# A written call order for each engine at the layer ends of a two-layer graph attention kernel

### What is the reference?

```python
for i in range(2):
    h = layer_norm(x, ln1_g[i], ln1_b[i])
    xl = (h @ Wl[i] + bl[i]).reshape(n, 2, 128)
    xr = (h @ Wr[i] + br[i]).reshape(n, 2, 128)
    e = leaky_relu(xl[src] + xr[dst], 0.2)
    score = einsum('ehd,hd->eh', e, att[i])
    smax = segment_max(score, dst)
    ex = exp(score - smax[dst])
    alpha = ex / (segment_sum(ex, dst)[dst] + 1e-16)
    g = segment_sum(xl[src] * alpha[..., None], dst).reshape(n, 256) + gat_b[i]
    x = x + (g @ proj_W[i] + proj_b[i])
    h = layer_norm(x, ln2_g[i], ln2_b[i])
    x = x + (gelu(h @ W1[i] + b1[i]) @ W2[i] + b2[i])
return layernorm(x0 + x)
```

### What was edited?

From step NO-6 (`DRAIN`) on, the loop over steps is replaced by a list of calls for each engine, the same functions as in the loop. T0 to T4 are the last five tiles. The gelu of T1 stands behind the last exponential, and T2 to T4 behind it. The last tiles get PSUM banks and output buffers of their own; the next layer's projection of a tile is made as two matmuls of 256 columns; gelu and the MLP's first matmuls signal per 128 columns. The table arithmetic, and the two bias additions of T2 to T4, go from VectorE to GpSimd, which also restarts the tables for the next layer; `begin_layer` is gone. Store addresses of T1 to T4 are loaded into registers together, ahead of the stores.

```diff
         for layer in range(L):
-            if layer > 0:
-                scratch(begin_layer, st, layer)
             with nc.Fori(0, n_pass) as _:
                 scratch(edge_pass, wts, st, layer)
...
+    T0, T1, T2, T3, T4 = range(NT - 5, NT)
+    DRAIN = NO - 6
+    def alt(t):
+        return {T2: ps[3], T3: ps[4], T4: ps[5]}.get(t, bank(t))
+    def slot(t):
+        return {T3: 2, T4: 3}.get(t, t % 2)
...
         # gpsimd, behind the gathers
+            bias_residual(T2)
+            next_places(pool)
+            bias_residual(T3)
+            if not last:
+                restart_places(pool)
+            bias_residual(T4)
+            pool.wait_ge(added, NO)
+            next_window(pool)
+            if not last:
+                restart_window(pool)
+            bias_middle(T2)
+            next_tables(pool)
+            bias_middle(T3)
+            bias_middle(T4)
+            pool.wait_ge(staged, NT)
+            link(pool, pool.tensor_copy(s["tab_s"][:, :], tf[:, :]))
...
+            pool.wait_ge(listed, 1)
+            set_dests(pool, s, layer, moved, tables_moved)
...
         # sync, last layer
+                old_rows(T3)
+                to1, to2, to3, to4 = [places_of(t) for t in (T1, T2, T3, T4)]
+                sp.sem_inc(listed)
+                old_rows(T4)
+                first_rows(T3)
+                store_out(T1, to1)
+                first_rows(T4)
+                store_out(T2, to2)
+                store_out(T3, to3)
+                store_out(T4, to4)
...
+            def project_right(t):
+                pe.wait_ge(h1_ready, t + 1)
+                pe.matmul(alt(t)[:, HD:2 * HD], h1[slot(t)][:, :], wn["wlr"][:, HD:2 * HD], start=True, stop=True
+                          ).then_inc(next_right, 1)
+            def project_left(t):
+                pe.matmul(bank(t)[:, 0:HD], h1[slot(t)][:, :], wn["wlr"][:, 0:HD], start=True, stop=True
+                          ).then_inc(next_left, 1)
...
         # tensor
-            for i in range(NO - 1, END):
...
+            widen(T1)
+            score(NO - 3)
+            project(NU - 3)
+            project(NU - 2)
+            turn(NO - 5)
+            turn_sums(T2)
+            project(NU - 1)
+            score(NO - 2)
+            score(NO - 1)
+            turn(NO - 4)
+            total(NO - 5)
+            total(NO - 4)
+            project_sums(T2)
+            turn(NO - 3)
+            total(NO - 3)
+            turn(NO - 2)
+            total(NO - 2)
+            turn(NO - 1)
+            total(NO - 1)
+            combine(T3, 0)
+            combine(T3, 1)
+            combine(T4, 0)
+            combine(T4, 1)
+            turn_sums(T3)
+            narrow(T1)
+            turn_sums(T4)
+            project_sums(T3)
+            project_sums(T4)
+            turn_second(T2)
+            widen(T2)
+            turn_second(T3)
+            turn_second(T4)
+            if not last:
+                turn_first(T1)
+            narrow(T2)
+            widen(T3)
+            widen(T4)
+            if not last:
+                project_right(T1)
+            narrow(T3)
+            narrow(T4)
...
         # scalar
+            weigh(NO - 4)
+            exponent(NO - 3)
+            weigh(NO - 3)
+            exponent(NO - 2)
+            exponent(NO - 1)
+            weigh(NO - 2)
+            weigh(NO - 1)
+            act.activation(spare[:, 0:1], s["eps_t"][:, 0:1], ACT.Gelu_apprx_tanh)
+            stage(T3, at_T3)
+            stage(T4, at_T4)
+            gelu(T1)
+            act.activation(spare[:, 1:2], s["eps_t"][:, 0:1], ACT.Sqrt)
+            bias_sums(T3)
+            deviation2(T2)
+            bias_sums(T4)
+            deviation1(T1)
+            deviation2(T3)
+            scale_second(T2)
+            deviation2(T4)
+            act.activation(spare[:, 2:3], s["eps_t"][:, 0:1], ACT.Gelu_apprx_tanh)
+            gelu(T2)
+            scale_second(T3)
+            scale_second(T4)
+            if not last:
+                scale_first(T1)
+            gelu(T3)
+            gelu(T4)
+            act.activation(spare[:, 3:4], s["eps_t"][:, 0:1], ACT.Sqrt)
...
         # vector
+            accumulate(NO - 2)
+            accumulate(NO - 1)
+            divide_sums(T3)
+            divide_sums(T4)
+            add_second(T1)
+            moments_first(T1)
+            normal_second(T2)
+            add_first(T3)
+            moments_second(T3)
+            add_first(T4)
+            moments_second(T4)
...
-                if i == node_step(NT - 1) + 4:
-                    next_pass()
-                if i == node_step(NT - 1) + 5:
-                    tables_moved = next_tables()
```

More of the change, by code:

```diff
@@ L713, in reset_state, with reset_tables @@
     pool.wait_ge(state, 6)
[L716 removed]
+def reset_tables(v, s, state, moved):
     v.memset(s["fresh"][:, 0:1], TOP).then_inc(moved, 1)
@@ L723, in reset_tables @@
     v.wait_ge(state, 6)
[L724 to L738, removed]
+    return 5
 def make_dests(v, s, layer, moved, n):
@@ L887, in edge_pass @@
     tf = sb("tf", [1, NT + 1], F32)
+    over = sb("over", [P, 1], F32)
+    on = sb("on", [P, 1], F32)
+    back = sb("back", [P, 1], F32)
     nm, acc = s["nm"], s["acc"]
@@ L909, in edge_pass @@
     ge = two("ge", [MLP // P, P])
-    x2 = two("x2", [D])
-    xn1 = two("xn1", [D])
+    x2 = [sb(f"x2{i}", [P, D], F32) for i in range(4)]
+    xn1 = [sb(f"xn1{i}", [P, D], F32) for i in range(4)]
     if last:
@@ L914, in edge_pass @@
     else:
-        h1 = two("h1", [P])
-        row = two("row", [H, RC])
+        h1 = [sb(f"h1{i}", [P, P], F32) for i in range(4)]
+        row = [sb(f"row{i}", [P, H, RC], F32) for i in range(4)]
         dots = sb("dots", [P, H, D], F32)
[L918 to L922, removed]
+        xrf = [sb(f"xrf{i}", [P, HD], F32) for i in range(4)]
+        rest = [sb(f"rest{i}", [P, HD], F32) for i in range(4)]
+        split = [sb(f"split{i}", [P, 3, HD], BF16) for i in range(4)]
+    CH = MLP // P
     def scores(g):
@@ L942, in col1 @@
     def col1(t):
-        return 3 if t % 2 == 0 else 1
+        return 4 if t == NT - 1 else 3 if t % 2 == 0 else 1
     def nodes(i, at):
-        return [t for t in range(NT) if node_step(t) + at - (2 if at >= 12 and t >= NT - 2 else 0) == i]
+        return [t for t in range(NT) if node_step(t) + at == i]
     def place(u):
@@ L999, in _ @@
             ranges(1)
-            for i in range(END):
+            for i in range(DRAIN):
                 for u in range((i + 4) * M, (i + 5) * M):
@@ L1015, in _ @@
                     for t in nodes(i, 13):
[L1016 to L1024, removed]
+                        store_out(t, places_of(t))
@@ L1038, in _ @@
[L1038 to L1041, removed]
+                        store_split(t, place_of(t))
+            rels(NU - 3)
+            ranges(NO - 4)
+            if last:
+                store_out(T0, places_of(T0))
@@ new lines, in _ @@
+                for t in nodes(i, 0):
+                    combine(t, 1)
+                for t in nodes(i, 1):
+                    turn_sums(t)
+                for t in nodes(i, 2):
+                    project_sums(t)
+                for t in nodes(i, 6):
+                    widen(t)
+                if not last:
+                    for t in nodes(i, 14):
+                        project_right(t)
+                        project_left(t)
+            score(NO - 7)
+            turn(NO - 10)
@@ new lines, in _ @@
+            if not last:
+                turn_first(T0)
+            turn_second(T1)
+            total(NO - 11)
+            if not last:
+                project_right(T0)
+                project_left(T0)
+            turn(NO - 9)
+            project(NU - 11)
+            project(NU - 10)
+            total(NO - 10)
+            turn(NO - 8)
+            score(NO - 6)
+            total(NO - 9)
+            project(NU - 9)
+            project(NU - 8)
+            total(NO - 8)
+            combine(T2, 0)
@@ new lines, in gelu, with scale_first @@
+            def gelu(t):
+                hold(act, down_ready, t - 1)
+                for c in range(CH):
+                    up = bank(t) if c < CH // 2 else alt(t)
+                    act.wait_ge(up_ready, CH * t + (CH // 2 if t >= T2 and c < CH // 2 else CH))
+                    act.activation(ge[t % 2][:, c, :], up[:, c * P:c * P + P], ACT.Gelu_apprx_tanh,
+                                   bias=w["b1_col"][:, c:c + 1]).then_inc(gelu_ready, 1)
+            def scale_first(t):
+                act.wait_ge(xn1_turned, t + 1)
+                if t < T3:
+                    hold(act, next_left, t - 1)
+                act.activation(h1[slot(t)][:, :], bank(t)[:, 0:P], ACT.Identity, bias=wn["gcol"][:, 1:2],
+                               scale=wn["gcol"][:, 0:1]).then_inc(h1_ready, 1)
@@ new lines, in first_part, with second_part @@
+            def first_part(t):
+                act.wait_ge(xrf_ready, t + 1)
+                if t < T3:
```

(172 more changed lines are left out.)

764 lines of the change are left out of this document (424 added, 340 removed).

### What did one profiled run look like?

One profiled execution on the slowest core, in us unless ns is written; L12 is line 12 of the kernel. 1 busy time (PEld: TensorE's weight loads), 2 busy tenths in 40 slices (PEclk: granted clock), 3 DMA queues, 4 the chain that ended last, 5 costly groups with the idle time before them and its releaser, 6 DMA issues. The chain is left out here.

```text
span 2745.3 us, 67356 instructions
## 1 busy us (share of the span) xinstructions
PE 1943.9 (71%) x19783; PEld 1424.0 (52%) x19783; DVE 1234.8 (45%) x5168; ACT 1453.9 (53%) x3260; POOL 1542.0 (56%) x1664
## 2 busy tenths in 40 slices
PE   4567777767777777777755677777677767776775
PEld 2245555555555555555533455555555555555554
DVE  7334444444444444444442344444444444444444
ACT  4334555555555555555632455555555555555554
POOL 4666566566565555555316666556566555556550
PEclk9788889898888888899966988989989888989987
DMA  4544444444444444444314444444444444444440
GB/s 132 166 121 122 126 134 128 125 134 128 125 134 122 131 130 124 121 130 131 82 53 125 126 119 129 126 121 130 130 121 129 124 117 126 126 122 130 123 116 8
DMA packets 236751, 332.74 MB, mean 121 GB/s; under 512 B 51010, under 2 KB 160490, under 8 KB 236394
## 3 DMA queue, kind: packets, MB, share of 16 engines
q0 software_dynamic: 75072, 208.30, 29.0%
q1 hardware_dynamic: 161322, 120.16, 14.7%
HBM read 308.02 MB, written 20.25 MB: 120 GB/s over the span
## 5 line engine op out<-in xcount | busy, mean ns | idle before, releaser
L969 POOL DMA_INDIRECT rows<-table,src_t x1564 | 1491.1, 953 | 1009.6 <-remote 367.8
L1209 ACT ACTIVATE lz<-psum 128x512 f32<-128x512 f32 x782 | 453.3, 597 | 771.2 <-PE psum L1094 311.0
L1454 DVE SCALAR_TENSOR_TENSOR acc<-acc,keep,psum 128x129 f32 x782 | 272.7, 349 | 1178.0 <-remote 713.2
L1091 PE MATMUL psum<-ident,rows 128*128 128x128 f32 x3128 | 575.9, 310 | 121.5 <-issue 74.4
L1091 PEld LDWEIGHTS psum<-ident,rows 128*128 128x128 f32 x3128 | 438.6, 162 | 178.4 <-issue 125.2
L1143 PE MATMUL psum<-ident,ex 128*128 128x128 f32 x784 | 193.4, 328 | 325.1 <-issue 189.0
L1160 PE MATMUL psum<-rows,wgt 128*32 128x129 f32 x6256 | 308.5, 292 | 91.3 <-issue 81.2
L1094 PE MATMUL psum<-oh,xrw 96*128 96x256 bf16 x1564 | 354.5, 312 | 16.3 <-issue 16.1
L1230 ACT COPY hold_s<-psum 128x256 f32<-128x256 f32 x392 | 145.2, 370 | 396.2 <-DMA xr_split<-split 203.6
L1160 PEld LDWEIGHTS psum<-rows,wgt 128*32 128x32 f32 x6256 | 209.6, 119 | 215.1 <-issue 145.6
L1143 PEld LDWEIGHTS psum<-ident,ex 128*128 128x128 f32 x784 | 90.3, 154 | 424.6 <-issue 280.3
(11 more groups left out here) (245 smaller groups left out, 2058.1 us busy)
## 6 DMA issues: line engine op xcount, KB each, us to landing
xrw<-xr_split SPq DMA_DIRECT2D x782, 48.0 KB
relb<-rel_d SPq DMA_DIRECT2D x194, 192.0 KB
rows<-table,src_t POOLq DMA_INDIRECT x1564
relb<-cyc_d SPq DMA_DIRECT2D x194, 64.0 KB
xr_split<-split SPq DMA_DIRECT2D x50, 192.0 KB, 1.9
table<-row SPq DMA_DIRECT2D x50, 130.0 KB, 1.9
x_mid<-x SPq DMA_DIRECT2D x25, 64.0 KB
xo<-x_mid SPq DMA_DIRECT2D x25, 64.0 KB
```

The costliest lines, as they stand in the source:

```text
L969: pool.indirect_dma_start(rows[:, ring(u), t, u % M, :, :].rearrange("p h c -> p (h c)"), None, s["tables"][layer][0:NP, :], bass.Indirect ...
L1091: pe.matmul(z[:, o:o + P], rows[:, ring(u), t, u % M, h, 0:D], s["ident"][:, :], is_transpose=True, start=(h == 0 and t == 0), stop=False, ...
L1209: act.activation(lz[:, u % (2 * M), :], ps[u % M][:, :], ACT.Relu).then_inc(lz_ready, 1)
L1454: m = v.scalar_tensor_tensor(a, a, s["keep"][:, u:u + 1], sum_bank(g)[:, c:c + D + 1], ALU.mult, ALU.add)
```

### How fast was the old version?

| | |
|---|---|
| median of 3 runs | 2743.26 us (2736.68 to 2747.66) |
| the profiled execution | 2747.02 us, span 2745.3 us |
| busy share of the span | PE 71%, PEld 52%, DVE 45%, ACT 53%, POOL 56% |
| last gather of the first layer issued | 1347.44 us |
| first gather of the second layer issued | 1432.53 us |
| last gather of the second layer issued | between 2670 and 2680 us |

### Faster or slower?

Run time went up by 4.4%.

The kernel became slower: 2862.48 us (median of 8 runs, 2857.58 to 2867.39) against 2741.91 us (8 runs, 2736.68 to 2747.66) of the kernel before on the same chip, a ratio of 1.044 with a 95% interval of 1.0426 to 1.0453. The profiled execution took 2861.16 us, its span is 2859.5 us, 114.2 us more than before.

What follows compares the result with a forecast made beforehand. No engine is full at a layer end; a chain of waits between engines bounds it. Savings of 5.8 + 6 + 3 + 2 + 5 = 22 us from 2743 us gave a forecast of 2720 us, range 2698 to 2738 us.

Steps and rivals of the forecast that it cites:

- keep their order and, I expect, their pace: Edge steps before the two layer ends: expected unchanged in order and pace, with no term in the sum.
- The phase between the layers: Between the layers, first table reset to next layer's first gather: 5.8 us, should go nearly whole with tables restarted by GpSimd.
- VectorE's table arithmetic, moved to GpSimd: At the layer ends: 6 us saved of a 7.2 us stretch in the last layer, an estimated 3 us in the first.
- The gelu moved behind the last exponential: Last exponentials of each layer: avoids a table load back to exp, saving 2.5 us a layer, 5 us in all.
- the store addresses loaded ahead: End of the last layer, the stretch after 2734.24 us: shortened by 2 us.
- The way to the other side: Layer ends: fixed-order stalls at a lowered clock add 12 us each, only the phase saved, 2761 us; slower by over 0.5%: 0.08.

### Why was the forecast wrong?

The forecast was 2720 us, 23 us faster; the kernel took 2862.48 us. **The step that failed is the sentence that the edge steps before the layer ends "keep their order and, I expect, their pace".** The sum of the forecast had no term for this loop, so it put it at nothing. The steps kept their order: on TensorE, VectorE and ScalarE the loop has the same instructions in the same sequence, but for the address loads and the signals. They lost 136 us of pace, 59.7 us in the first layer and 76.4 us in the second.

The main cause is a detail of the change that stands in the loop and not at the layer ends. So that the last tiles' gelu can start on half a product, each of the four matmuls of 128 columns that widen a tile for the MLP now sends a signal of its own, for every tile. With these four signals alone put into the kernel before, it took 2849.43 us against 2736.64, a ratio of 1.0397 (1.0353 to 1.0442). The whole change costs 1.044, and its loop alone 5.0% (136 of 2741.91 us). Taken the other way, out of the changed kernel with the staging's address loads put back, they brought it from 1.0483 to 1.0183. Four signals behind the four gelus, with four waits for them, cost nothing (0.9997, 0.9981 to 1.0012).

How it costs is seen in the step that stages a tile. In the second layer TensorE issues the second projection of that step some 1.2 us behind the copy of the scores, in all these kernels (medians of 1.17 to 1.35 us). In the kernel before its signal comes at 1.79 us, and ScalarE's two relus run back to back. With the four widening signals it comes at 4.71 us, and the second relu starts at 4.73 instead of 2.45 us. That step is a full one for ScalarE: the staging copies, the relus and a gelu between two table loads of 1.28 us each stand there in a fixed order ahead of the exponential, and TensorE's next transposes wait for it. In the changed kernel the exponential comes 3.0 us later (10.06 instead of 7.07 us), and TensorE stood 187.9 us in all for exponentials instead of 108.5 us. Together a tile's period goes from 50.7 to some 54.6 us.

TensorE's clock takes part in this, and how much is open. In one staging step of the changed kernel (from 1983.6 us on) the granted clock falls from the higher of its two levels, 2.4 GHz, to the lower, 1.2 GHz, at some 1989.4 us, behind matmuls that came singly, and 2 us before TensorE begins to wait for the exponential; four transposes behind that wait take 1.06 us instead of 0.60. So here the late exponential is not what lowers the clock, and this is the order in 15 of 17 tiles of the second layer; in the first layer the clock falls some 0.6 us after the wait has begun. Over the loop of the second layer the mean granted clock (as a share of 2.4 GHz) falls from 0.88 to 0.82 while the time grows from 1237.3 to 1313.7 us; their product is the same within about 1%, so a loss of this size could come from the clock alone. In the first layer the clock falls only from 0.86 to 0.85 while the time grows from 1253.8 to 1313.5 us, so there the clock explains little. With the four widening signals alone in the kernel before, the clock is 0.86 in the first layer's loop and 0.83 in the second's. No run held the clock fixed: the runs show that the signals bring the loss, and not how it divides between the late relu and the slower clock.

The other differences in the loop add less than they cost alone. Both address loads ahead of the staging copy delay that copy by 0.5 us; alone they made the kernel before slower by 1.0116 (1.0099 to 1.0132), but put back in the changed kernel they brought nothing (1.0483). The two effects do not add up here. With signals and loads both as before, the changed kernel still took 1.0158 (1.013 to 1.0185) with a signal that adds 4, and 1.0109 (1.0081 to 1.0137) with one that adds 1, though its layer ends gained as much as before: so the loop still loses some 2% of the time by a cause that was not found. The second relu is late there as well (3.3 us in the second layer), and the clock is lower: on one chip the loop of the second layer took 1249.6 us at 0.84 with signals and loads as before, and 1222.0 us at 0.88 in the kernel before with the four gelu signals, which cost nothing. What still differs, SyncE's loading of addresses ahead of the stores, the split projection in the first layer, buffers and semaphores, was not tried.

The layer ends came out as forecast in sum: 22 us forecast, 21.5 us measured, and in the kernels with parts undone the two ends again took 74.7 to 76.1 and 64.0 to 65.7 us instead of 85.1 and 75.5. That the terms were right is not shown by this, and the agreement may be luck in part: the mean granted clock rose at both ends, from 0.74 to 0.84 between the layers and from 0.73 to 0.82 at the end, which was no term of the sum. One by one:

- The phase between the layers, which resets the tables, forecast at 5.8 us: right in kind, a little large. From the last store to the first gather it was 9.3 us and is 4.7 us, so 4.6 us.
- VectorE's table arithmetic, moved to GpSimd, forecast at 6 us in the last layer and 3 us in the first: it is out of the chain that ends the kernel, but GpSimd takes 1.0 to 1.6 us for most operations of 391 elements that took VectorE 0.3 to 0.6 us. The moved bias additions met a new wait: in the first layer VectorE stood 7.16 us for one of them, because GpSimd had stood 14.71 us for rows that SyncE fetched late and then did 4.0 us of table arithmetic. In the last layer GpSimd stood 2.00 us for such rows. No run took these apart.
- The gelu moved behind the last exponential and the store addresses loaded ahead, forecast at 5 and 2 us: the order is as written in the trace; their own worth was not measured.
- The way to the other side that was named, engines that stall at the layer ends in their fixed order and at a lowered clock, to 2761 us, did not happen; the clock there rose. The time went up where the forecast had not looked.

The Trainium skill, "TensorE: Matmul & The Clock Gate", section "The cost: per-tile semaphore tail", gives for the tiles of a packed product 26.3 ns for each signal of a matmul, one behind the other, and holds one signal on the last to be sound and cheaper. In the trace of the kernel before with the four signals added, the four come 0.04 us apart, above that figure but as small in kind. An estimate from this page of the Trainium skill for the three added signals on each of 50 tiles is 3.9 us. The run that added them measured 112.8 us, and the measurement decides: the cost here is in what the signals delay, not in the signals.

What stays open is why a few signals of TensorE push back the signal of a projection that stands behind them by 3 us. TensorE's records in that step have a stretch of some 4 us in which matmuls come one by one, 0.7 or 1.4 us apart, with gaps that the profile calls "issue"; before, the projection's signal gets out ahead of it, and after, it does not. The runs show that these signals decide it, not by what mechanism. The delay is not new with them: in the first layer of the kernel before, 8 of 17 tiles have the second relu at 3.3 to 4.7 us, and single periods there take up to 54.1 us. The four signals make the rule of what was there at times.

### What carries over to other kernels?

A change to the end of a loop that shares functions with the loop changes the loop as well: compare, call by call, what the steady steps do, signals and register loads included, and multiply by the number of tiles before counting the gain at the ends. Put a signal for each part of a product only where somebody uses the part; here three tiles of a layer did, and all 25 paid. When a pipelined loop loses an even few per cent, lay one period of each trace side by side from the same instruction, and find the first row that is late.

### What did the runs show of the hardware?

- Three more signals of TensorE for each of 50 tiles cost 112.8 us, 0.75 us a signal, though they come 0.04 us apart; the same number on ScalarE's gelus cost nothing measurable (ratio 0.9997).
- A copy made 0.5 us late by a register load cost 0.63 us a tile in the kernel before (31.3 us in all); taken out of the changed kernel, where the relu behind that copy was late for another reason, it gave nothing back (1.0483 against 1.044).
- GpSimd needed 1.0 to 1.6 us for most operations on one row of 391 elements; this line is of the last layer of the kernel after:

```profile
2806.38 1.28 POOL L972 TENSOR_SCALAR at_s<-at_s,step 1x391 f32<-1x391 f32 x1
```

VectorE took 0.40 us for it in the kernel before.
